# Last stage of a quantised feed-forward kernel: tiles turned by DMA in place of TensorE, outputs added in DRAM, w_down quantised earlier

## The chip, the cores and the metric

One core of one Trainium2 chip. The metric is the time of the whole kernel on the device in microseconds (us). Durations below come from one profiled execution, whose span runs from the first to the last instruction.

## The reference

Input x has 2048 rows of 512 columns. With `xn = layernorm(x)` the result is `x + xn @ (w_attn * mask).T + ffn(xn)`. The FFN is what matters here (hidden width 1376):

```
xq, wg, wu = qdq(xn[:, up_index]), qdq(w_gate[:, up_index]), qdq(w_up[:, up_index])   # last 128 columns kept
h   = silu(xq @ wg.T) * (xq @ wu.T)                       # 2048 x 1376
hq  = qdq(h[:, down_index]);  wd = qdq(w_down[:, down_index])   # last 128 of 1376 kept, 1248 quantised
out = hq @ wd.T * out_scale + xn @ lr_A @ lr_B
```

`qdq` takes one scale for the tensor, s = max|v|/(448*6), which needs all of `h` before any of it can be quantised; then a scale for each block of 16 columns, and rounds the quotient to the levels 0, 0.5, 1, 1.5, 2, 3, 4, 6.

## The kernel before, in words

The rows are 16 tiles of 128 (t = 0 to 15). Every product runs in float16 as three matmuls (high*high, high*low, low*high; `three`, L463 to L465), each operand being split into a high and a low half. The five engines each run one list of instructions in the order written here, and meet at semaphores; there is no planner.

**h.** The hidden width is cut into chunks c = 0, 1, 2 of 512, 512 and 352 columns. `gate_up(c, t, p)` on TensorE computes gate and up products of one chunk and tile (24 matmuls) into two PSUM banks; `silu` on ScalarE (L1385) reads the gate bank, `h_mult` on VectorE (L1021) multiplies with the up bank and writes h to SBUF, `h_max` (L1027) takes the maxima of blocks of 16. The running number of a chunk and tile is u = 16c + t; product u waits until h_mult has done u-2. Loop `pair1` runs chunk 1, two tiles per turn; in its first 6 turns it also quantises the last gate/up weight tiles, and it takes the block maxima of chunk 0 beside chunk 1 (two per turn of the loop).

**w_down.** While chunk 2 runs (u = 32 to 47), w_down is quantised in four parts c: TensorE turns 11 blocks of 128x128 float32 (`turn`, L454) into banks 5 to 7, VectorE does head (maxima, clip, inverse, scaled: L726, L733, L738, L748), shifted, level, dequantised (L758, L765, L777), ScalarE the square between them (`magic`, L795), TensorE turns the 11 blocks back (`turn_groups`), ScalarE takes the high halves (L1465) and VectorE the low halves (L1154). Four products of chunk 2 lie between the two turnings of each part. The low halves of part 3 are put off into the last stage.

**Last stage.** The largest |h| is reduced on VectorE (L1178, L1180), then over the partitions by GpSimd (L371), and scalars follow (L1191 to L1196). Then per tile t:

- VectorE: clip (L733), inverse (L738), `scaled` (quotient h*6/scale, three pieces, L748), all for t+2; `shifted` (L758), `level` (L765) of t; three low halves of t-1 out of PSUM (L1221); `result` of t-2 (L1230: PSUM product times a scalar plus `acc`).
- ScalarE: `b_kept` (128 columns, L1475), square (L795), three high halves out of PSUM (L1483).
- GpSimd: `dequantised` (level times block scale, L410).
- TensorE: `b_turn` turns 11 blocks of float32 (L454) into banks 2 to 4 or 5 to 7, then `down` runs 33 matmuls of 512 columns into bank t%2.
- SyncE issues the DMAs: it waits until all products of h are done (L327), loads `acc` (x plus attention, stored earlier to `acc_dram`, L316) for t+2 (L330) and stores the output (L334).

```
pe.wait_ge(h_mul, 3 * NT)
b_turn(0, 0)
pe.wait_ge(QD.lo, 3 * KT)
b_turn(1, 1)
down(0, 0)
with pe.Fori(1, NT // 2) as i:
    b_turn(2 * i, 0)
    down(2 * i - 1, 1)
    b_turn(2 * i + 1, 1)
    down(2 * i, 0)
down(NT - 1, 1)
```

Of the kernel before, what the change touches and what calls it, by code (L numbers as in the profile page):

```python
# [47 lines left out]
def ffn_kernel(nc, x, w_attn, mask, w_gate, w_up, w_down, out_scale, lr_a, lr_b, up_index, down_index, out,  # L48
# [22 lines left out]
    NG = 4  # L71
    TG = T // NG

# [7 lines left out]
    with ExitStack() as ctx:  # L81
# [55 lines left out]
        ba = [scratch(FP) for _ in range(3)]  # L137
        bz = [scratch(FP // 2).bitcast(BF16) for _ in range(2)]
        bq = [scratch(FP), None]
        bsmall = [scratch(3 * NBH).rearrange("p (s b) -> p s b", s=3) for _ in range(3)]  # L140
        assert at <= D * CJ[2]
        at = D * CJ[2]
        bq[1] = scratch(FP)

        xt = RX[:, :].bitcast(F16).rearrange("p (k s n) -> p k s n", k=KT, s=2)
        ht = RX[:, 0:2 * FP].bitcast(F16).rearrange("p (b s f) -> p b s f", b=2, s=2)
        accb = [RX[:, 2 * FP + p * D:2 * FP + (p + 1) * D] for p in range(2)]
        outb = [RX[:, 2 * FP + (2 + p) * D:2 * FP + (3 + p) * D] for p in range(2)]
# [25 lines left out]
        flat = ps[:, :, :].rearrange("p b n -> p (b n)")  # L174

# [43 lines left out]
        b_ld = [sem(f"acc_loaded{p}") for p in range(2)]  # L219
        b_st = [sem(f"out_stored{p}") for p in range(2)]  # L220

        class Quant:


            def __init__(self, n):
                self.P = sem(f"{n}_source_ready")
                self.bmax, self.t, self.iq = (sem(f"{n}_{s}") for s in ("bmax", "clipped", "inverse"))
                self.a, self.r = (sem(f"{n}_{s}") for s in ("scaled", "magic"))
                self.w, self.q, self.dq = (sem(f"{n}_{s}") for s in ("shifted", "level", "dequantised"))
                self.kept, self.T = sem(f"{n}_kept"), sem(f"{n}_turned_back")  # L230
                self.hi, self.lo = sem(f"{n}_high"), sem(f"{n}_low")

        QW, QT, QD, QB = Quant("w"), Quant("x"), Quant("d"), Quant("h")
# [30 lines left out]
        wd_stores = [len(range(p, FT, 4)) for p in range(4)]  # L264


        @block.sync
        def _(sp):
# [57 lines left out]
            sp.wait_ge(a_st, 16 * NT)  # L326
            sp.wait_ge(h_mm, 3 * NT)  # L327

            def load(t, p):
                sp.dma_start(accb[p], acc_dram[bass.ds(t, 1)].rearrange("a p d -> p (a d)")).then_inc(b_ld[p], 16)  # L330

            def store(t, p):
                sp.wait_ge(b_out, t + 1)
                sp.dma_start(out_rows[bass.ds(t, 1)].rearrange("a p d -> p (a d)"), outb[p]).then_inc(b_st[p], 16)  # L334
# [7 lines left out]
            for p in range(2):  # L342
                store(NT - 2 + p, p)
# [5 lines left out]
        def _(pool):  # L349
# [95 lines left out]
            def h_scaled_back(t):  # L445
                if t >= 2:
                    pool.wait_ge(QB.T, 3 * (t - 1))
                dequantised(QB, t, ba[t % 3], bsmall[t % 3], NBH, bq[t % 2])
            for t in range(NT):
                h_scaled_back(t)  # L450

# [19 lines left out]
        def _(pe):  # L471
# [92 lines left out]
            def gate_up(c, t, p):  # L564
                n = CH[c][1]
                u = NT * c + t
                bank = (2, 2, 0)[c] + 2 * p
# [90 lines left out]
            with pe.Fori(NW - J1, NT // 2) as i:  # L658
                pair1(i, w=False)


# [10 lines left out]
            for c in range(KT):  # L672
                if c == 0:
                    pe.wait_ge(h_mul, 2 * NT)
# [12 lines left out]
            def down(t, p):  # L687
                pe.wait_ge(QB.lo, 3 * t + 3)
# [8 lines left out]
            def b_turn(t, p):  # L697
                pe.wait_ge(QB.dq, t + 1)
                pe.wait_ge(QB.kept, t + 1)
                turn_groups(QB, bq[p], t, 2 + 3 * p)  # L700

            pe.wait_ge(h_mul, 3 * NT)
            b_turn(0, 0)
            pe.wait_ge(QD.lo, 3 * KT)
            b_turn(1, 1)
            down(0, 0)
# [92 lines left out]
        def _(v):  # L799
# [217 lines left out]
            def h_mult(c, t, p):  # L1017
# [3 lines left out]
                V.scalar_tensor_tensor(out=tile_of(hc[c], t), in0=ps[:, (3, 3, 1)[c] + 2 * p, 0:n], scalar=xu,  # L1021
# [118 lines left out]
            with v.Fori(NW - J1, NT // 2) as i:  # L1140
                pair1(i, w=False)
            h_mult(1, NT - 1, 1)
            for b in bq[0:1]:
                V.memset(b[:, F:FP], 0.0).then_inc(s_zero, 1)
            h_max(1, NT - 1)
# [12 lines left out]

            for c in range(KT):
# [78 lines left out]
            for t in range(1, NT):  # L1238
# [4 lines left out]
                if t >= 2:  # L1243
                    result(t - 2)
# [286 lines left out]
```

## Time and profile before

| | |
|---|---|
| median of 3 runs | 567.11 us (566.81 to 567.15) |
| the profiled execution: its time, its span | 564.84 us, 563.0 us |
| TensorE, VectorE, ScalarE, GpSimd busy | 89%, 77%, 35%, 21% of the span |
| mean granted TensorE clock | 0.972 |
| chain of waits, by engine | TensorE 73%, VectorE 13%, DMA 4%, ScalarE 3%, issue 3% |
| last stage, first clip to last instruction | 407.6 to 563.0 us |

In the profile PE is TensorE's matmuls, PEld its weight loads, DVE VectorE, ACT ScalarE, POOL GpSimd, SP SyncE, and SPq is SyncE's queue of DMA issues. `RH<-ps` means that a tile RH is written from ps (ps is PSUM; RH, RW, RX, RD are the four large SBUF buffers; in the last stage RH is h, RW scratch, RX the turned halves and outputs, RD w_down). "L1021" is a line of the kernel. A view of instructions in order of time merges equal ones (x3 is three of them) and gives their common start and length; the idle time in brackets is that of the engine ahead of the row, with what ended it.

### The profile page before, as it was taken

How to read it: one execution, taken by the hardware profiler on the slowest of the kernel's cores; microseconds unless marked ns; L12 is line 12 of the kernel's file. 1: busy time of each engine (PE TensorE's matmuls, PEld its weight loads, DVE VectorE, ACT ScalarE, POOL GpSimd, SP SyncE). 2: the span in 40 equal slices, each digit the busy share in tenths (PEclk: the TensorE clock that was granted, in tenths of full speed). 3: DMA queues.
4: the chain of work that ended last, by engine and by line, in shares of the span. 5: the costliest groups of instructions: out<-in, count | busy, mean ns of one | idle time of the engine just before them, and what ended most of it. 6: DMA issues, size and time to landing. Idle time of an engine off the chain costs nothing.

```text
span 563.0 us, 8313 instructions
## 1 busy us (share of the span) xinstructions
PE 498.4 (89%) x2734; PEld 283.9 (50%) x2734; DVE 433.8 (77%) x779; ACT 198.4 (35%) x360; POOL 120.6 (21%) x118
## 2 busy tenths in 40 slices
PE   5557469997999999999999989999717999999997
PEld 2335445554555555445444446666514555555553
DVE  2889948878778887755767347878799999999951
ACT  2665434332544444422231103232332442442320
POOL 6720252350222212270000000000013313313310
PEclk9999789999999999999999999999957999999999
DMA  8994789983010000060000000000100221221221
GB/s 264 387 385 163 253 261 363 383 300 145 19 39 20 20 0 0 1 189 17 0 0 0 0 0 2 1 1 0 39 0 0 76 63 50 75 72 40 75 75 38
DMA packets 28232, 53.67 MB, mean 95 GB/s; under 512 B 5456, under 2 KB 10576, under 8 KB 28208
## 3 DMA queue, kind: packets, MB, share of 16 engines
q1 hardware_dynamic: 22816, 34.75, 17.5%
q0 software_dynamic: 5392, 18.62, 10.0%
q8 instruction: 13, 0.21, 0.2%
q14 instruction: 11, 0.09, 0.0%
HBM read 32.19 MB, written 21.17 MB: 95 GB/s over the span
## 4 chain that ended last, share of the span: by engine, by line
PE 73%; DVE 13%; DMA 4%; ACT 3%; issue 3%; POOL 2%; SPq 1%; DVEq 0%; ACTq 0%; POOLq 0%
PE ps L463 20%; PE ps L465 20%; PE ps L464 20%; PE ps L454 11%; DMA RH<-in_L_attn_data_dram 2%; DVE RX L844 1%; DVE amx L840 1%; DMA gate_up_turned_dram<-RH 1%; DVE RW L814 1%; DMA RH<-gate_up_turned_dram,uix 1%; PE ps L560 1%; DVE RH L1021 1%; POOL RH L374 1%; ACT RH L1385 1%; DVE RW L748 1%
## 5 line engine op out<-in xcount | busy, mean ns | idle before, releaser
L463 PE MATMUL ps<-RW,RX 128*128 128x512 f16 (+1 forms) x448 | 161.8, 361 | 0.3 <-DVE RH L1021 0.3
L464 PE MATMUL ps<-RW,RX 128*128 128x512 f16 (+1 forms) x448 | 161.6, 361 | 0.0
L465 PE MATMUL ps<-RW,RX 128*128 128x512 f16 (+1 forms) x448 | 161.5, 361 | 0.0
L454 PE MATMUL ps<-ident,RW 128*128 128x128 f32 x300 | 49.2, 318 | 31.6 <-POOL RW L410 13.1
L1021 DVE SCALAR_TENSOR_TENSOR RH<-ps,sc,RH 128x512 f32 (+2 forms) x48 | 32.7, 681 | 48.9 <-ACT RH L1385 48.9
L463 PE MATMUL ps<-RD,RX 128*128 128x512 f16 x176 | 67.0, 380 | 0.0
L464 PE MATMUL ps<-RD,RX 128*128 128x512 f16 x176 | 67.0, 380 | 0.0
L465 PE MATMUL ps<-RD,RX 128*128 128x512 f16 x176 | 66.9, 380 | 0.0
L465 PEld LDWEIGHTS ps<-RW,RX 128*128 128x128 f16 (+1 forms) x448 | 43.9, 98 | 44.7 <-issue 0.6
L1385 ACT ACTIVATE RH<-ps,sc 128x512 f32 (+2 forms) x48 | 30.7, 641 | 98.6 <-PE ps L465 98.6
L463 PEld LDWEIGHTS ps<-RW,RX 128*128 128x128 f16 (+1 forms) x448 | 43.9, 98 | 41.2 <-DVE RH L1021 1.0
L464 PEld LDWEIGHTS ps<-RW,RX 128*128 128x128 f16 (+1 forms) x448 | 43.9, 98 | 40.6 <-issue 0.3
L454 PEld LDWEIGHTS ps<-ident,RW 128*128 128x128 f32 x300 | 40.5, 163 | 42.2 <-issue 23.6
L1483 ACT ACTIVATE RX<-ps,sc 128x512 f16<-128x512 f32 (+1 forms) x48 | 28.2, 650 | 85.7 <-PE ps L454 85.7
L410 POOL TENSOR_TENSOR RW<-RW 128x1248 f32<-128x1248 f32 x16 | 37.1, 2316 | 98.2 <-DVE RW L765 98.2
L454 PE MATMUL ps<-ident,RH 128*128 128x128 f32 x208 | 34.2, 306 | 14.0 <-ACT RH L1307 8.1
L726 DVE TENSOR_REDUCE small<-ps 128x24 f32<-128x384 f32 (+1 forms) x42 | 26.9, 640 | 24.2 <-PE ps L560 15.9
L371 POOL PARTITION_ALL_REDUCE sc<-sc x7 | 2.4, 375 | 195.8 <-DVE sc L1180 154.1
L454 PEld LDWEIGHTS ps<-ident,RH 128*128 128x128 f32 x208 | 26.9, 157 | 19.7 <-ACT RH L1307 10.2
L1221 DVE SCALAR_TENSOR_TENSOR RX<-ps,sc,RX 128x512 f16<-128x512 f32 (+1 forms) x48 | 30.8, 698 | 0.4 <-ACT RX L1483 0.4
L1343 ACT ACTIVATE qd<-ps 128x128 f32<-128x128 f32 x30 | 8.3, 278 | 63.6 <-DVE qa L748 63.6
L765 DVE SCALAR_TENSOR_TENSOR RW<-RW 128x1248 f32<-128x1248 bf16 x20 | 29.1, 1456 | 0.6
(141 smaller groups left out, 714.4 us busy)
## 6 DMA issues: line engine op xcount, KB each, us to landing
RH<-in_L_attn_data_dram SPq DMA_DIRECT2D x8, 512.0 KB, 10.2
x_turned_dram<-RX SPq DMA_DIRECT2D x16, 256.0 KB, 4.6
gate_up_turned_dram<-RH SPq DMA_DIRECT2D x4, 1024.0 KB, 6.0
acc_dram<-RH SPq DMA_DIRECT2D x16, 256.0 KB, 4.2
RX<-acc_dram SPq DMA_DIRECT2D x16, 256.0 KB, 2.7
out_dram<-RX SPq DMA_DIRECT2D x16, 256.0 KB, 2.0
RD<-in_L_ffn_w_down_dram SPq DMA_DIRECT2D x1, 2752.0 KB, 16.7
gate_up_turned_dram<-RH SPq DMA_DIRECT2D x2, 768.0 KB, 8.1
```

The lines of the kernel that those rows point to most:

```text
L410: g.tensor_tensor(blocks(dst[:, 0:nb * BLOCK]), blocks(a[:, 0:nb * BLOCK]), spread(scales[:, 1, 0:nb], nb), ALU.mult).then_inc(Z.dq, 1)
L454: return nc.tensor.transpose(dst, src, ident[:, :])
L463: nc.tensor.matmul(dst, lh, rh, start=first, stop=False)
L464: nc.tensor.matmul(dst, lh, rl, start=False, stop=False)
L465: return nc.tensor.matmul(dst, ll, rh, start=False, stop=last)
L726: nc.vector.tensor_reduce(self.bmax, blocks(self.src), AX.X, ALU.max, apply_absolute_value=True).then_inc(self.Z.bmax, 1)
L765: nc.vector.scalar_tensor_tensor(out=self.a[:, 0:n], in0=self.z[:, 0:n], scalar=FLOOR, in1=self.a[:, 0:n], op0=ALU.add, op1=ALU.subtract, ...
L1021: V.scalar_tensor_tensor(out=tile_of(hc[c], t), in0=ps[:, (3, 3, 1)[c] + 2 * p, 0:n], scalar=xu, in1=tile_of(hc[c], t), op0=ALU.mult, op1= ...
L1221: V.scalar_tensor_tensor(out=lo, in0=four(ps[:, 2 + 3 * (t % 2) + g, 0:nf * P]), scalar=k6h, in1=hi, op0=ALU.mult, op1=ALU.subtract).then_ ...
L1343: A.activation(dst[:, QX:D], ps[:, bank, QX:D], ACT.Copy, scale=scale).then_inc(Z.kept, 1)
L1385: A.activation(tile_of(hc[c], t), ps[:, (2, 2, 0)[c] + 2 * p, 0:n], ACT.Silu, scale=xg).then_inc(h_silu, 1)
L1483: A.activation(four(ht[:, t % 2, 0, f0 * P:(f0 + nf) * P]), four(ps[:, 2 + 3 * (t % 2) + g, 0:nf * P]), ACT.Copy, scale=k6h).then_inc(QB.h ...
```

## The change

- **Turning by DMA.** In the last stage TensorE turns nothing. ScalarE writes the high half `hr` (`high`) and VectorE the low half `lr` (`low`) of all 1408 columns, in float16 and not yet turned, to SBUF; SyncE turns each with one transposing DMA per tile and half into `ht`. SyncE waits for the product t-2 (`b_mm`) before it issues the two DMAs of t.
- **Quotient in PSUM.** Quotient and shifted value of a tile live in the PSUM banks that the turnings no longer need (`pa`), the level goes to SBUF (`ba`, two buffers). The clips of tiles 1 to 15 are one instruction, in place in `hb`.
- **Output.** `store_acc` writes x plus attention straight into the output in DRAM. `result` moves to ScalarE (product times scalar), and GpSimd issues an accumulating DMA that adds it to the output in DRAM (`add`). The loads of `acc` are gone.
- **First tile in pieces** of 512, 512 and 384 columns, each with its own steps, DMAs and semaphore; VectorE does the dequantising of this tile; `down(0)` starts on the first piece.
- **w_down earlier.** The four parts start after u = 27 (tile 11 of chunk 1, `WD0` = 28), so parts 0 to 3 lie around u = 28 to 43, and u = 44 to 47 follow. The block maxima of chunk 0, tiles 12 to 15, are taken in part 0 ahead of its low halves. Chunk 1 uses banks 0 to 3. The low halves of part 3 are no longer put off. The maxima of `h` are reduced in three parts, the last one over one tile.

Core of the diff (scratch layout, semaphores and renamings left out):

```diff
@@ sync
-                sp.dma_start(acc_dram[bass.ds(t, 1)].rearrange("a p d -> p (a d)"), tile_of(x_raw, t)).then_inc(a_st, 16)
+                sp.dma_start(out_rows[bass.ds(t, 1)].rearrange("a p d -> p (a d)"), tile_of(x_raw, t)).then_inc(a_st, 16)
...
-            sp.wait_ge(h_mm, 3 * NT)
-            load(0, 0)
-            load(1, 1)
-            with sp.Fori(0, NT // 2 - 1) as i:
-                for p in range(2):
-                    store(2 * i + p, p)
-                    load(2 * i + p + 2, p)
...
+            for g, (at, n, _) in enumerate(PIECES):
+                cols = slice(at, at + n)
+                for s, (rows, ready) in enumerate(((hr, QB.hi), (lr, QB.lo))):
+                    sp.wait_ge(ready, g + 1)
+                    sp.dma_start(ht[:, 0, s, cols].rearrange("p (f r) -> p f r", r=P), rows[0][:, cols],
+                                 transpose=True).then_inc(f_T[g], 16)
+            for t in range(1, NT):
+                p = t % 2
+                if t >= 2:
+                    sp.wait_ge(b_mm, t - 1)
+                for s, (rows, ready, done) in enumerate(((hr, QB.hi, b_Th), (lr, QB.lo, b_Tl))):
+                    sp.wait_ge(ready, through(t))
+                    sp.dma_start(ht[:, p, s, :].rearrange("p (f r) -> p f r", r=P), rows[p],
+                                 transpose=True).then_inc(done[p], 16)
@@ gpsimd
+            def add(t):
+                pool.wait_ge(b_out, t + 1)
+                g.dma_start(out_rows[t], outb[t % 2], accum_op=ALU.add).then_inc(b_st[t % 2], 16)
+            pool.wait_ge(a_st, 16 * NT)
+            for t in range(1, NT):
                 h_scaled_back(t)
+                if t >= 3:
+                    add(t - 3)
@@ tensor
             for c in range(KT):
-                if c == 0:
-                    pe.wait_ge(h_mul, 2 * NT)
...
-                for q in range(4):
-                    gate_up(2, 4 * c + q, q % 2)
+                for u in range(WD0 + 4 * c, WD0 + 4 * c + 4):
+                    gate_up(u // NT, u % NT, u % 2)
                 pe.wait_ge(QD.dq, c + 1)
                 pe.wait_ge(QD.kept, c + 1)
                 turn_groups(QD, bq[0], c, 5)
+            for u in range(WD0 + 4 * KT, 3 * NT):
+                gate_up(u // NT, u % NT, u % 2)
...
+            def down(t, p, n):
+                if isinstance(t, int) and t == 0:
+                    pass
+                else:
+                    pe.wait_ge(b_Th[p], 16 * n)
+                    pe.wait_ge(b_Tl[p], 16 * n)
                 if positive(t - 1):
                     pe.wait_ge(b_out, t - 1)
                 for f in range(FT):
+                    if not positive(t) and f % 4 == 0:
+                        pe.wait_ge(f_T[f // 4], 32)
...
-            b_turn(0, 0)
...
-            with pe.Fori(1, NT // 2) as i:
-                b_turn(2 * i, 0)
-                down(2 * i - 1, 1)
-                b_turn(2 * i + 1, 1)
-                down(2 * i, 0)
-            down(NT - 1, 1)
+            down(0, 0, 0)
+            down(1, 1, 1)
+            down(2, 0, 1)
+            with pe.Fori(1, NT // 2 - 1) as i:
+                down(2 * i + 1, 1, i + 1)
+                down(2 * i + 2, 0, i + 1)
+            down(NT - 1, 1, NT // 2)
@@ vector, w_down part c (u = WD0 + 4 * c)
+                h_mults(u + 3)
+                if c == 0:
+                    for t in range(NT - 4, NT):
+                        h_max(0, t)
...
+                d_lows(c)
+                h_maxima(u + 3)
                 if c == 0:
                     v.wait_ge(h_red, 2 * NT)
+                    largest(0, 0, CH[2][0], 0, NT)
+            for u in range(WD0 + 4 * KT, 3 * NT):
+                h_mults(u)
+                h_maxima(u)
@@ vector, last stage
+            def low(t, cols):
+                p = t % 2
+                return V.scalar_tensor_tensor(out=lr[p][:, cols], in0=bq[p][:, cols], scalar=k6h, in1=hr[p][:, cols],
+                                              op0=ALU.mult, op1=ALU.subtract)
...
+            clip(0, 1)
+            inverse(0)
+            v.wait_ge(h_rec, 1)
+            for (at, _, _), part in zip(PIECES, hcols(0)):
+                quotient(0, part, at).then_inc(QB.a, 1)
+            clip(1, NT)
+            first_levels(0)
+            first_levels(1)
+            first_low(0)
+            first_levels(2)
+            first_low(1)
             b_scaled(1)
+            first_low(2)
             b_scaled(2)
+            b_shift(1)
             for t in range(1, NT):
-                b_levels(t)
-                b_lows(t - 1)
+                b_level(t)
+                if t + 1 < NT:
+                    b_shift(t + 1)
                 if t + 2 < NT:
                     b_scaled(t + 2)
-                if t >= 2:
-                    result(t - 2)
+                b_low(t)
@@ scalar, last stage
+            b_magic(2)
+            for t in range(1, NT):
+                b_high(t)
+                if t + 1 < NT:
+                    b_kept(t + 1)
                 if t + 2 < NT:
                     b_magic(t + 2)
+                if t >= 2:
+                    result(t - 2)
```

`b_high(t)` waits for the dequantised tile t (`QB.dq`) and for the DMA of the high half of t-2; `b_low(t)` for `b_high(t)` and the DMA of the low half of t-2; `result(t)` on ScalarE for the product t and the output DMA of t-2.

## Rows read from the trace of the kernel before

**Rows 1.** The page: busy time and share of each engine.

```profile
PE 498.4 (89%) x2734; PEld 283.9 (50%) x2734; DVE 433.8 (77%) x779; ACT 198.4 (35%) x360; POOL 120.6 (21%) x118
```

**Rows 2.** Busy time by stretch: ends, length, engines (instructions), granted clock, DMA share, GB/s.

```profile
406.00:409.00 3.00, 0.00 (x0) 0.00 (x0) 2.28 (x12) 0.31 (x1) 0.38 (x1) 0.97 0.15 59
409.00:412.00 3.00, 0.00 (x0) 0.00 (x0) 2.93 (x7) 1.44 (x2) 0.00 (x0) 0.50 0.00 0
...
428.00:430.00 2.00, 2.00 (x9) 0.78 (x7) 1.97 (x2) 2.00 (x4) 0.00 (x0) 0.67 0.00 0
...
444.30:452.60 8.30, 8.30 (x47) 4.45 (x45) 8.20 (x12) 3.07 (x5) 2.32 (x1) 1.00 0.17 63
```

**Rows 3.** TensorE in order of time: start, length, instruction, idle before.

```profile
351.66 1.61 PE L454 MATMUL ps<-ident,RD 128*128 128x128 f32 x11 [0.66 <-DVE RD L1154]
...
418.11 2.58 PE L454 MATMUL ps<-ident,RW 128*128 128x128 f32 x11 [13.14 <-POOL RW L410]
425.72 2.58 PE L454 MATMUL ps<-ident,RW 128*128 128x128 f32 x11 [5.03 <-issue]
...
559.26 0.38 PE L465 MATMUL ps<-RD,RX 128*128 128x512 f16 x1
```

**Rows 4.** Why TensorE sat idle before its turnings, 290 to 432 us: total, times.

```profile
  DVE RD L1154: 2.0, 3
  DVE RH L1021: 1.7, 1
```

**Rows 5.** VectorE in order of time, 312 to 406 us.

```profile
312.38 0.69 DVE L962 SCALAR_TENSOR_TENSOR RW<-ps,RW 128x512 f16<-128x512 f32 x1 [2.86 <-ACT RW L1337]
...
318.56 1.86 DVE L1027 TENSOR_REDUCE hb<-RH  x3
...
404.39 0.58 DVE L1021 SCALAR_TENSOR_TENSOR RH<-ps,sc,RH 128x352 f32<-128x352 f32 x1 [1.77 <-ACT RH L1385]
...
405.56 0.52 DVE L1178 TENSOR_REDUCE amx<-hb 128x1 f32<-128x352 f32 x1
```

**Rows 6.** VectorE: the clip of tile 0, with GpSimd idle.

```profile
407.58 0.32 DVE L733 TENSOR_SCALAR RW<-hb,sc 128x78 f32<-128x78 f32 x1
```

**Rows 7.** DMA issues: destination, source, count, KB each, median us from issue to landing.

```profile
RX<-acc_dram SPq DMA_DIRECT2D x16, 256.0 KB, 2.7
out_dram<-RX SPq DMA_DIRECT2D x16, 256.0 KB, 2.0
...
w_down_turned_dram<-RW SPq DMA_DIRECT2D x6, 256.0 KB, 7.6
```

**Rows 8.** One tile of the last stage on VectorE, ScalarE and GpSimd, in order of time.

```profile
495.54 1.45 DVE L758 SCALAR_TENSOR_TENSOR RW<-RW 128x1248 f32<-128x1248 bf16 x1
497.03 1.46 DVE L765 SCALAR_TENSOR_TENSOR RW<-RW 128x1248 f32<-128x1248 bf16 x1
498.40 1.93 DVE L1221 SCALAR_TENSOR_TENSOR RX<-ps,sc,RX 128x512 f16<-128x512 f32 x3
500.25 0.76 DVE L733 TENSOR_SCALAR RW<-hb,sc 128x78 f32<-128x78 f32 x1
501.04 0.64 DVE L738 RECIPROCAL RW<-RW 128x78 f32<-128x78 f32 x1
501.71 1.60 DVE L748 SCALAR_TENSOR_TENSOR RW<-RH,RW 128x512 f32<-128x512 f32 x3
...
496.61 1.25 ACT L795 ACTIVATE RW<-RW 128x1248 bf16<-128x1248 f32 x1
...
498.63 2.32 POOL L410 TENSOR_TENSOR RW<-RW 128x1248 f32<-128x1248 f32 x1 [6.03 <-DVE RW L765]
```

**Rows 9.** GpSimd issuing DMAs of its own, and VectorE at that time.

```profile
68.12 3.28 POOL L374 DMA_INDIRECT RH<-gate_up_turned_dram,uix  x1 [4.34 <-DMA gate_up_turned_dram<-RH]
71.70 0.94 POOL L374 DMA_INDIRECT RH<-gate_up_turned_dram,uix  x1 [0.30 <-issue]
...
68.00 2.35 DVE L923 SCALAR_TENSOR_TENSOR RW<-RW,sc 128x2048 f16<-128x2048 f32 x1
```

More of the change, by code:

```diff
@@ L71, in ffn_kernel @@
     NG = 4
+    WD0 = 2 * NT - 4
     TG = T // NG
@@ L1139, in _ @@
             low2(2, NW - 1, 6)
[L1140 to L1145, printed above, removed]
+            h_mult(1, WD0 - NT - 1, 1)
+            h_max(1, WD0 - NT - 1)
+            v.wait_ge(h_mul, WD0)
+            V.memset(bq[0][:, F:FP], 0.0).then_inc(s_zero, 1)
             v.wait_ge(s_dsc, 5)
@@ L1197, in _ @@
             v.wait_ge(s_hsc, 4)
-            def b_tile(t):
-                parts = [tile_of(hc[c], t)[:, 0:min(n, QH - at)] for c, (at, n) in enumerate(CH)]
-                return Tile(v, QB, t, parts, NBH, loh, hih, None, ba[t % 3], bz[t % 2], bq[t % 2], bsmall[t % 3],
-                            bmax=hb[:, bass.ds(t, 1), 0:NBH].rearrange("p a b -> p (a b)"))
-            def b_scaled(t):
-                if t >= 3:
-                    v.wait_ge(QB.dq, t - 2)
-                new = b_tile(t)
-                new.clip(wait=False)
-                new.inverse()
-                new.scaled()
@@ L1212, in b_levels @@
-            def b_levels(t):
-                now = b_tile(t)
-                now.shifted()
-                now.level()
-            def b_lows(t):
-                for g, (f0, nf) in enumerate(GROUPS):
-                    v.wait_ge(QB.hi, 3 * t + g + 1)
-                    hi, lo = (four(ht[:, t % 2, s, f0 * P:(f0 + nf) * P]) for s in range(2))
-                    V.scalar_tensor_tensor(out=lo, in0=four(ps[:, 2 + 3 * (t % 2) + g, 0:nf * P]), scalar=k6h,
-                                           in1=hi, op0=ALU.mult, op1=ALU.subtract).then_inc(QB.lo, 1)
@@ new lines, in inverse, with quotient @@
+            def inverse(t):
+                v.wait_ge(h_clip, 1 if t == 0 else 2)
+                V.reciprocal(rec[t % 3], hb[:, t, 0:NBH]).then_inc(h_rec, 1)
+            def quotient(t, part, at):
+                n = part.shape[-1]
+                b = at // BLOCK
+                return V.scalar_tensor_tensor(
+                    out=blocks(pa[t % 2][:, at:at + n]), in0=blocks(part), scalar=LEVEL,
+                    in1=spread(rec[t % 3][:, b:b + n // BLOCK], n // BLOCK), op0=ALU.mult, op1=ALU.mult)
@@ new lines, in shift, with levels @@
+            def shift(t, cols):
+                a = pa[t % 2][:, cols]
+                return V.scalar_tensor_tensor(out=a, in0=bz[t % 2][:, cols], scalar=FLOOR, in1=a, op0=ALU.add,
+                                              op1=ALU.add)
+            def levels(t, cols):
+                return V.scalar_tensor_tensor(out=ba[t % 2][:, cols], in0=bz[t % 2][:, cols], scalar=FLOOR,
+                                              in1=pa[t % 2][:, cols], op0=ALU.add, op1=ALU.subtract, reverse1=True)
@@ new lines, in b_scaled, with b_shift, b_level @@
+            def b_scaled(t):
+                inverse(t)
+                v.wait_ge(h_rec, t + 1)
+                for (at, _, _), part in zip(PIECES, hcols(t)):
+                    m = quotient(t, part, at)
+                m.then_inc(QB.a, 1)
+            def b_shift(t):
+                v.wait_ge(QB.r, through(t))
+                shift(t, slice(0, QH)).then_inc(QB.w, 1)
+            def b_level(t):
+                v.wait_ge(QB.w, through(t))
+                if t >= 2:
+                    v.wait_ge(QB.dq, through(t - 2))
+                levels(t, slice(0, QH)).then_inc(QB.q, 1)
@@ new lines, in b_low @@
+            def b_low(t):
+                p = t % 2
+                if t == 2:
+                    for g in range(3):
+                        v.wait_ge(f_T[g], 32)
+                elif t > 2:
+                    v.wait_ge(b_Tl[p], turns(t - 2))
+                v.wait_ge(QB.hi, through(t))
+                low(t, slice(0, FP)).then_inc(QB.lo, 1)
+            clip(0, 1)
[3 more added lines that the diff above has]
+                quotient(0, part, at).then_inc(QB.a, 1)
@@ L1460, in _ @@
                 magic(act, QD, c, QH, bz[0], ba[0])
-                for q in range(4):
-                    silu(2, 4 * c + q, q % 2)
+                for u in range(WD0 + 4 * c, WD0 + 4 * c + 4):
+                    silus(u)
                 for g, (f0, nf) in enumerate(GROUPS):
@@ new lines, in high, with b_high @@
+            def high(t, cols):
+                return A.activation(hr[t % 2][:, cols], bq[t % 2][:, cols], ACT.Copy, scale=k6h)
+            def b_high(t):
+                p = t % 2
+                if t == 2:
+                    for g in range(3):
+                        act.wait_ge(f_T[g], 32)
+                elif t > 2:
+                    act.wait_ge(b_Th[p], turns(t - 2))
+                act.wait_ge(QB.dq, through(t))
+                act.wait_ge(QB.kept, t + 1)
+                high(t, slice(0, FP)).then_inc(QB.hi, 1)
```

213 lines of the change are left out of this document (119 added, 94 removed).

## The prediction

> **What bounds the kernel now.** The page comes first: TensorE is busy for 89% of the span and VectorE for 77% [rows 1], a mean over stages, so I went on to the busy time by stretch. In the last stage one tile takes 8.3 us, in which TensorE is busy throughout at full clock, VectorE for 8.2, ScalarE 3.1, GpSimd 2.3, and the DMA engines for 17% (the last of these rows) [rows 2]. Two engines are full there. TensorE's 8.3 us are 33 matmuls of 512 columns at a start-to-start of 0.2155 us, 7.1 us, and 1.2 us of float32 turnings. Between the last product of h (TensorE ends near 405) and the first `down` (428) it mostly stands still, at half clock from 409 on (first two of the same rows), with idle times of 13.14 and 5.03 us [rows 2, 3].
>
> **w_down from u = 28 on.** Four effects; all times are of TensorE.
> (1) The wait for h_mul that stood before part 0 goes: 1.7 us [rows 4]. In its place the part waits for the low halves of the last gate/up weight, which end at 312.38 + 0.69 = 313.1 [rows 5], while TensorE is through with that weight at about 311.6. That is 1.5 us: net -0.2.
> (2) Between parts 0 and 1 TensorE needs the low halves of part 0; so far such a wait cost about 0.66 us, three times [rows 3, 4]. Now four maxima of chunk 0 stand ahead of them on VectorE, 0.6 us each (1.86 for three) [rows 5]: +2.4. silu and h_mult there work on 512 columns rather than 352 (0.58 for 352 [rows 5]; by width +0.26, both overlap a little): +0.3. The later start of the next head adds 0.2. Sum +2.9.
> (3) Part 3 is turned back ahead of the last four products, no longer behind the last: +1.2, now on the path. Its low halves lie beside these products and cost nothing there; without that cover they would be 1.7.
> (4) The last reduction covers one tile instead of sixteen: 0.52 [rows 5] becomes about 0.15: -0.4.
> Total +3.5. The first clip moves from 407.6 [rows 6] to 411.1.
>
> **The first tiles.** From that clip, on VectorE: clip and inverse 1.0, three quotient pieces 1.5, the clip of fifteen tiles (1170 elements; at the pace of the 1.45 us for 1248 it is 1.4, at double pace 0.7; I take 1.3, near the row), three steps on 512 columns at 0.6 each (0.58 times 512/352 less overlap) 1.8, the same for piece two 1.8, low half 0.6: 8.0. The transposing DMA of the piece then has to land; the trace has no such DMA, the nearest small ones land in 2.0 and 2.7 us [rows 7]; I take 2.3. `down(0)` starts at 421.4, against 428 before. TensorE is at half clock: before, it ran from 425.72 to about 429.3 at half (0.67 over 428 to 430 [rows 2]), 3.6 us, so half of that, 1.8 us, is lost again; down(0) = 7.1 + 1.8 = 8.9, end 430.3. Pieces two and three land meanwhile.
> Tile 1 is late, not tile 0. VectorE after 8.0: levels of piece three 1.0, low half 0.6, quotient of tile 1 with inverse 2.2, low half 0.5, quotient of tile 2 2.2, shift 1.5, level 1.5, sum 17.5. GpSimd 0.1 + 2.32, high halves on ScalarE 0.1 + 1.4 (1.25 times 1408/1248), low halves on VectorE 1.65 (1.45 likewise) [rows 8]: 23.0; landing 2.7: `down(1)` starts at 411.1 + 25.7 = 436.8. The 6.5 us of idle bring the clock down as the wait near 409 did (0.97, then 0.50), 1.8 us more. down(1) ends at 445.7. Before, it ended at 559.5 less 14 products (99.6) and 13 turnings (15.6), 444.3: at this point the new kernel is 1.4 us behind.
>
> **Each later tile.** TensorE loses the 1.2 us of turning, 13 times: 99.6 us for 14 products ends them at 545.3, 14.2 earlier than 559.5 [rows 3]. This holds if nothing else takes over 7.1 us:
> VectorE: level 1.5, shift 1.5 (start-to-start [rows 8]), inverse 0.7, quotient 1.5, low half 1.65: 6.85. It loses the per-tile clip (0.76), the output sum (0.75) and a little of the low halves. PSUM operands I cost as SBUF ones: L748 with a PSUM source and L765 without both take 1.46.
> The loop level, GpSimd, ScalarE, low half: 1.5 + 0.1 + 2.3 + 0.1 + 1.4 + 0.1 + 1.65 = 7.15. It is as long as the product, but starts with slack: the halves of tile t are ready about 3 us before product t-2 ends.
> ScalarE: 1.4 + 0.3 + 1.25 + 0.7 = 3.7. Its new wait (`result(t-2)` for product t-2) holds back `high(t+1)`: 0.7 + 1.4 + 1.65 after that product the halves of t+1 are ready, 3.3 us before they are wanted. GpSimd: 2.3 + 1.25 for the output DMA (0.94 and 0.30) [rows 9]; its wait for `result` holds back the next dequantising, which comes later anyway.
> **The DMAs** are the open price. SyncE may issue the two of tile t only when product t-2 has freed `ht`; behind its wait stand all further ones, and `down(t)` waits for both. Call L the time from the end of product t-2 to both having landed. Product t-1 covers 7.1 us of it; above that every us costs half a us per tile, 7 us in all. Lower end: two plain transfers at the store's pace (256 KB in 2.0 us, here 352 KB each, overlapping), about 4. Upper end from rows: two in series at 7.6 [rows 7], 15.2, which would add 57 us. I take under 7.1, cost 0, because the rows of DMAs issued one or two at a time (2.0, 2.7) are the nearest; the 7.6 stood in a queue behind others. The accumulating DMAs replace a load and a store of equal bytes.
>
> The Trainium skill disagrees with itself about such a DMA, and the rows can't settle it, since none of them transposes. DMA: Bandwidth & Descriptors, section Latency and other measured facts, gives 261 GB/s for a transposing DMA, an estimate of 2.8 us for 2 x 360 kB. VectorE: DVE Perf Modes, section The three transpose paths, gives 1309 ns for one 128x128 block; if 22 blocks went singly, an estimate of 28.8 us for L, and a total near 710 us.
>
> **The end.** Before, 559.5 to 563.0: 3.5 us. Now: result on ScalarE 0.2 + 0.7, issue by GpSimd 1.25, and an accumulating DMA that reads as well as writes: between the store alone (2.0) and load plus store (4.7), 2.9 taken. 5.1, that is +1.6. Span 545.3 + 5.1 = 550.4, 12.6 less than 563.0. The profiled execution took 564.84 in all, the median is 567.11; I take 12.6 off the median: 554.5.
>
> **Rivals.**
> A. The transposing DMAs take the place of the turnings as the bound. L halfway between two plain landings in series (2 x 2.7 = 5.4) and the upper end is 10.3: 3.2 us over, times 7 = 22.4, and 1.5 for the first two tiles: 554.5 + 23.9 = 578.4. The point from which this decides is 12.6/7.5 = 1.7 us over, L = 8.8. For it: two halves per tile on one queue, both behind one wait, no row for this kind. Against it: 83% of the DMA time is free. The block-by-block DMA, with L at 15.2 or more, is its far end: 554.5 + 61 = 615 or more.
> B. GpSimd and VectorE block each other. Rows speak for it: a clip of 78 columns takes 0.76 us and ends with GpSimd's instruction (498.63 + 2.32 = 500.95, clip to 501.01) [rows 8], against 0.32 when GpSimd is idle [rows 6]; and GpSimd's DMA issue took 3.28 us beside a VectorE instruction with two SBUF inputs, against 0.94 [rows 9]. The clip is hoisted out, but quotient and low half have two SBUF inputs, and the output DMAs are issued by GpSimd. If an issue of 0.95 falls into VectorE's or GpSimd's part of the loop each time, it is 8.1 instead of 7.15, over 14 tiles +14 less 3 of slack: 565.5.
> The Trainium skill (SBUF — State Buffer, section Who interferes with whom) has a rule for it: a VectorE instruction with two SBUF inputs contends with a GpSimd instruction that reads SBUF. By that rule the quotient waits for GpSimd's 2.3 us: it would start 0.3 later than I have it, and low still waits for ScalarE, so the sum stays; the trace agrees as to the DMA issue.
> C. The earlier w_down costs nothing, as VectorE takes the four maxima before silu is done: 554.5 - 2.5 - 1.8 (if the clock also holds) = 550.2. Against it: `h_mults(u + 3)` stands ahead of them in VectorE's list.
>
> **Chances.** Forecast 0.58; A around 578 with L from 8.8 to 13: 0.22; its stretch from 7.1 to 8.8 (555 to 567): 0.06; its far end over 600: 0.03; B 0.07; C 0.04. Faster by over 0.2% (1.1 us, about what a measurement of this kernel can tell from no change): forecast, C, most of B and of the short stretch, 0.71. Within 0.2%: 0.03. Slower: 0.26. The range for 8 in 10: down to 548 for C and the bounds of the end (2.0 to 4.7) and of the clip; up to 584, L = 11.1. For the forecast alone it is 550 to 560.
>
> **What would show it.** In the trace after: no L454 rows in the last stage, products starting every 7.1 us with no idle time before them. A: idle time before every second `down`, released by a DMA, and landings of transposing DMAs over 4 us each. B: VectorE rows stretched beside GpSimd's, and products waiting although the DMAs were issued late. w_down: an idle stretch of about 3.5 us between parts 0 and 1, and the first clip at about 411. Clock: half over about 3.6 us at down(0) and at down(1). The forecast is wrong if a product waits for the DMA pair for more than 1.7 us on average over two tiles, or if the first clip comes later than 415.

## The result, and the profile after

| | before | after |
|---|---|---|
| median of 18 runs each, us | 565.57 (562.85 to 567.29) | 560.87 (558.08 to 564.03) |
| ratio, 95% interval | | 0.9924 (0.9903 to 0.9944), -4.3 us |
| profiled execution, its span, us | 564.84, 563.0 | 560.83, 558.9 |
| span less the start of the last gate/up turning | 251.9 | 246.2 |

Faster, as forecast, by a third of the 12.6 us. The last line needs a word. The change first acts behind the last turning of a gate/up weight, at 311.11 before and at 312.70 after. The 1.6 us ahead of it lie in work that both do alike, but for the target of the stores of x plus attention and the PSUM banks of chunk 1. They look like scatter between single executions: the kernel before itself, but for its last store, has this point at 313.70 (experiment 2), and variants of the new kernel have it between 308.26 and 313.32. So below I count from it ("from the mark"). By that the change gives 5.7 us in these two traces; the timed ratio gives 3.2 to 5.5.

The page of the kernel after, against [rows 1] and the DMA rows [rows 7]; the queue lines are packets, MB and share of 16 engines:

```profile
PE 483.2 (86%) x2558; PEld 263.8 (47%) x2558; DVE 416.2 (74%) x727; ACT 204.0 (37%) x348; POOL 131.9 (24%) x133
...
q1 hardware_dynamic: 64416, 37.90, 24.3%
q0 software_dynamic: 7696, 22.81, 15.9%
...
out_dram<-RX POOLq DMA_DIRECT2D x16, 256.0 KB, 4.0
...
RX<-RX SPq DMA_TRANSPOSE x36, 3.8
```

TensorE has 176 matmuls fewer (11 turnings in each of 16 tiles), and is busy for 15 us less. Where it stands still now, in order of time (answers to [rows 3]):

```profile
312.70 0.60 PE L493 MATMUL ps<-ident,qd 128*128 128x128 f32 x4
314.76 1.39 PE L493 MATMUL ps<-ident,RD 128*128 128x128 f32 x11 [1.46 <-issue]
...
341.41 1.60 PE L493 MATMUL ps<-ident,RD 128*128 128x128 f32 x11 [3.33 <-DVE RD L1186]
...
423.61 0.59 PE L502 MATMUL ps<-RD,RX 128*128 128x512 f16 x1 [14.27 <-DMA RX<-RX]
...
440.19 0.59 PE L502 MATMUL ps<-RD,RX 128*128 128x512 f16 x1 [6.86 <-DMA RX<-RX]
...
543.09 0.38 PE L502 MATMUL ps<-RD,RX 128*128 128x512 f16 x1 [0.35 <-issue]
...
549.99 0.38 PE L504 MATMUL ps<-RD,RX 128*128 128x512 f16 x1
```

Between `down(1)` (440.19) and `down(15)` (543.09) no product waits over 0.22 us for anything. The stretches (columns as in [rows 2]): `down(0)` and the first 5.5 us of `down(1)` run at half clock, then everything at full clock, with the DMA engines busy for 85% of the time, where they were for 17%. The last stretch is the end, with nothing moving:

```profile
421.00:427.00 6.00, 3.39 (x9) 1.19 (x10) 5.86 (x13) 2.15 (x4) 0.00 (x0) 0.50 0.42 85
...
441.00:449.00 8.00, 8.00 (x28) 3.22 (x27) 7.51 (x9) 4.14 (x6) 3.31 (x2) 0.71 0.50 92
470.00:540.00 70.00, 70.00 (x327) 31.70 (x325) 58.20 (x57) 30.30 (x37) 29.05 (x19) 1.00 0.85 137
...
555.00:558.00 3.00, 0.00 (x0) 0.00 (x0) 0.00 (x0) 0.00 (x0) 0.00 (x0) 0.50 0.00 0
```

The clips of VectorE, against [rows 6]:

```profile
412.81 0.32 DVE L1250 TENSOR_SCALAR hb<-hb,sc 128x78 f32<-128x78 f32 x1
...
415.36 0.92 DVE L1250 TENSOR_SCALAR hb<-hb,sc 128x1170 f32<-128x1170 f32 x1
```

One tile, against [rows 8]. The loop is L1269 on VectorE, L476 on GpSimd, L1585 on ScalarE, L1274 on VectorE, back to the next L1269: 7.18 us from 492.16 to 499.35 (the next L1274), beside a product of 7.1:

```profile
492.16 1.69 DVE L1274 SCALAR_TENSOR_TENSOR RX<-RW,sc,RX 128x1408 f16<-128x1408 f32 x1 [0.20 <-ACT RX L1585]
493.77 1.45 DVE L1269 SCALAR_TENSOR_TENSOR RW<-RW,ps 128x1248 f32<-128x1248 bf16 x1
495.13 1.46 DVE L1265 SCALAR_TENSOR_TENSOR ps<-RW,ps 128x1248 f32<-128x1248 bf16 x1
496.50 0.63 DVE L1254 RECIPROCAL RW<-hb 128x78 f32<-128x78 f32 x1
497.16 1.98 DVE L1259 SCALAR_TENSOR_TENSOR ps<-RH,RW 128x512 f32<-128x512 f32 x3
...
497.76 1.47 ACT L1585 ACTIVATE RX<-RW,sc 128x1408 f16<-128x1408 f32 x1 [3.84 <-issue]
...
495.37 2.31 POOL L476 TENSOR_TENSOR RW<-RW,hb 128x1248 f32<-128x1248 f32 x1 [4.05 <-DVE RW L1269]
497.64 0.87 POOL L481 DMA_DIRECT2D out_dram<-RX  x1
```

The end. The last accumulating DMA is issued at 551.45; SyncE, which waits for its landing, is through at 555.5. But GpSimd's DRAIN, the row that closes an engine's list of instructions, takes 7.24 us, counted from the start of that last DMA issue, and ends at 558.7:

```profile
550.47 0.69 ACT L1603 ACTIVATE RX<-ps,sc 128x512 f32<-128x512 f32 x1 [6.95 <-PE ps L504]
...
551.45 0.86 POOL L481 DMA_DIRECT2D out_dram<-RX  x1 [6.78 <-ACT RX L1603]
...
L82 POOLq DRAIN  x1: 7242/7242/7242, 551.4 to 551.4; - x1
...
L82 SPq DRAIN  x1: 13/13/13, 555.5 to 555.5; - x1
```

The same instruction was there before, as long, but beside TensorE's last products: GpSimd's work ended 20 us ahead of the span's end. That drain ends 5.1 us after GpSimd's last arithmetic (539.76 + 2.31), and GpSimd issued no DMA in that stage.

```profile
L81 POOLq DRAIN  x1: 7419/7419/7419, 539.7 to 539.7; - x1
```

**Where 6.9 us went.** From the mark the forecast was -12.6 and the trace shows -5.7. Start of `down(1)`: 1.8 later than forecast. From there to the end of the last product (550.2): 110.0 against 108.5, 1.5 more. From there to the end of the span: 8.7 against 5.1, 3.6 more.

### The profile page after: what moved, and what is told of

It is laid out like the page before. It is cut to its first block, busy times and chain, and to the rows that moved or that the text cites. A ratio compares the mean times of both kernels' runs of the same rounds, so it can differ in the third digit from the quotient of the medians.

```text
span 558.9 us, 7773 instructions
## 1 busy us (share of the span) xinstructions
PE 483.2 (86%) x2558; PEld 263.8 (47%) x2558; DVE 416.2 (74%) x727; ACT 204.0 (37%) x348; POOL 131.9 (24%) x133
## 4 chain that ended last, share of the span: by engine, by line
PE 68%; DVE 15%; DMA 5%; ACT 4%; issue 4%; POOL 2%; SPq 1%; DVEq 0%; POOLq 0%; ACTq 0%
PE ps L502 20%; PE ps L504 20%; PE ps L503 20%; PE ps L493 7%; DMA RH<-in_L_attn_data_dram 2%; DVE RX L878 1%; DVE amx L874 1%; DMA gate_up_turned_dram<-RH 1%; DVE RW L848 1%; DMA RH<-gate_up_turned_dram,uix 1%; PE ps L599 1%; DVE ps L1259 1%; POOL RH L401 1%; DVE RH L1055 1%; ACT RH L1479 1%
## 5 line engine op out<-in xcount | busy, mean ns | idle before, releaser
L502 PE MATMUL ps<-RD,RX 128*128 128x512 f16 x176 | 68.8, 391 | 21.5 <-DMA RX<-RX 21.1
L503 PE MATMUL ps<-RD,RX 128*128 128x512 f16 x176 | 68.7, 391 | 0.0
L504 PE MATMUL ps<-RD,RX 128*128 128x512 f16 x176 | 68.6, 390 | 0.0
L476 POOL TENSOR_TENSOR RW<-RW,hb 128x1248 f32<-128x1248 f32 x15 | 34.6, 2309 | 76.8 <-DVE RW L1269 76.8
L1585 ACT ACTIVATE RX<-RW,sc 128x1408 f16<-128x1408 f32 (+2 forms) x18 | 24.1, 1338 | 63.7 <-issue 38.4
L760 DVE TENSOR_REDUCE small<-ps 128x24 f32<-128x384 f32 (+1 forms) x42 | 26.8, 639 | 23.5 <-PE ps L599 15.9
L502 PEld LDWEIGHTS ps<-RD,RX 128*128 128x128 f16 x176 | 17.6, 100 | 44.5 <-issue 25.0
L493 PE MATMUL ps<-ident,RW 128*128 128x128 f32 x124 | 24.9, 355 | 13.8 <-ACT RW L1364 8.0
L493 PEld LDWEIGHTS ps<-ident,RH 128*128 128x128 f32 x208 | 27.4, 159 | 19.2 <-ACT RH L1401 10.6
L1274 DVE SCALAR_TENSOR_TENSOR RX<-RW,sc,RX 128x1408 f16<-128x1408 f32 (+2 forms) x18 | 27.4, 1520 | 9.5 <-ACT RX L1585 9.4
L1259 DVE SCALAR_TENSOR_TENSOR ps<-RH,RW 128x512 f32<-128x512 f32 (+1 forms) x48 | 30.5, 693 | 0.6
## 6 DMA issues: line engine op xcount, KB each, us to landing
RH<-in_L_attn_data_dram SPq DMA_DIRECT2D x8, 512.0 KB, 10.7
```

What stands on the lines that cost most here:

```text
L476: g.tensor_tensor(blocks(bq[t % 2][:, 0:QH]), blocks(ba[t % 2][:, 0:QH]), spread(hb[:, t, 0:NBH], NBH), ALU.mult).then_inc(QB.dq, 1)
L493: return nc.tensor.transpose(dst, src, ident[:, :])
L502: nc.tensor.matmul(dst, lh, rh, start=first, stop=False)
L503: nc.tensor.matmul(dst, lh, rl, start=False, stop=False)
L504: return nc.tensor.matmul(dst, ll, rh, start=False, stop=last)
L760: nc.vector.tensor_reduce(self.bmax, blocks(self.src), AX.X, ALU.max, apply_absolute_value=True).then_inc(self.Z.bmax, 1)
```

## The experiments

Ratios are to the kernel before, timed on the same chip, with 95% intervals; the kernel after stands at 0.9924.

**1. The end without GpSimd.** SyncE loads the partial outputs of tiles 14 and 15, VectorE adds them, SyncE stores them; GpSimd's last work is the add of tile 13.

```diff
-            for t in range(NT - 3, NT):
-                add(t)
+            add(NT - 3)
...
+                V.scalar_tensor_tensor(out=outb[p], in0=ps[:, p, :], scalar=sdh, in1=accb[p], ...)
...
+                sp.dma_start(out_rows[NT - 2 + p], outb[p]).then_inc(b_end, 16)
```

> Edit of the changed kernel: tiles 14 and 15 go out as before the change (SyncE loads x plus attention, VectorE multiplies and adds, SyncE stores); tiles 0 to 13 still by GpSimd's accumulating DMA. In the changed kernel the last product ends at 550.4 and the span at 558.9, with GpSimd's closing drain running from 551.4 to 558.7 and the output landed at 555.3. Theory (the drain behind a DMA of GpSimd's holds the end): the end shrinks from 8.5 to about 3.5 us, the time falls by 5 us, ratio to before about 0.983. Rival (only the longer issue and landing of the accumulating DMA count, the rest of the end is there with any queue): falls by 2 to 3 us, and the span still ends over 3 us after the landing.

0.9854 (0.9827 to 0.9881), 556.92 us. The last matmul starts at 549.07, the span is 552.9: 3.8 us behind it, instead of 8.9 (before: 3.7). From the mark the span is 4.8 us shorter than after's, by the ratios 4.0, where 5 were expected. The drain takes 8.02 us beside the products:

```profile
549.65 0.75 DVE L1358 SCALAR_TENSOR_TENSOR RX<-ps,sc,RX 128x512 f32<-128x512 f32 x1 [6.81 <-PE ps L514]
...
L82 POOLq DRAIN  x1: 8024/8024/8024, 535.8 to 535.8; - x1
```

The end of the kernel after was GpSimd's. How much of it the accumulation takes, and how much comes with GpSimd as the issuer of any last DMA, the next one parts.

**2. The kernel before, its last store issued by GpSimd**, as a plain store, with nothing accumulated.

```diff
-                store(NT - 2 + p, p)
+            g.dma_start(out_rows[NT - 1], outb[1]).then_inc(b_end, 16)
```

> Edit of the kernel before: the store of tile 15 is issued by GpSimd instead of SyncE, a plain DMA, nothing accumulated. Theory (a closing drain of about 7.2 us on GpSimd behind any DMA of its own): the span ends 7.2 us after that issue begins, about 5 us later than before. Rival (the long end of the changed kernel comes from accumulating): a drain of under 3 us, the span 1 us longer.

One run, 571.17 beside 568.53. From the last matmul (561.66) to the span's end (569.3): 7.6 instead of 3.7. The drain is 5.92 us here, and the plain store has landed 3.1 us before it ends:

```profile
563.23 0.74 POOL L453 DMA_DIRECT2D out_dram<-RX  x1 [18.75 <-DVE RX L1233]
...
L81 POOLq DRAIN  x1: 5916/5916/5916, 563.2 to 563.2; - x1
L81 SPq DRAIN  x1: 13/13/13, 566.0 to 566.0; - x1
```

The drain was expected nearer to the 7.2 of the kernel after, and the end 5 us later; it is 3.9 (3.7 by the span from the mark). So of the 5.2 us by which the end grew, 3.9 come with GpSimd as the last issuer. The other 1.3 are the later landing of the accumulating DMA, 3.8 us from its issue against 2.5 for this store. In both traces the drain ends 3.4 us after the landing, and in all twelve traces in which GpSimd issues a DMA last it ends 3.1 to 3.4 us after it, however long that took: a DMA that lands in 2.5 us has a drain of 5.92, one that lands in 7.6 (second kernel of 8) one of 10.70. Whether GpSimd would end a kernel as late with arithmetic as its last work, no run shows.

**3. Maxima of chunk 0 ahead of the silu wait.** The four `h_max(0, t)` go to places of part 0 where VectorE stands idle.

```diff
+                if c == 0:
+                    for t in range(NT - 4, NT - 2):
+                        h_max(0, t)
                 h_mults(u + 2)
                 h_maxima(u + 2)
-                h_mults(u + 3)
                 if c == 0:
-                    for t in range(NT - 4, NT):
+                    for t in range(NT - 2, NT):
                         h_max(0, t)
+                h_mults(u + 3)
```

> Edit of the changed kernel: the four block maxima of chunk 0, tiles 12 to 15, are spread over the idle times of VectorE ahead of silu in part 0 of w_down, no longer between silu and the low halves of the part. Theory (they hold TensorE up by 2.4 us at the second part): the idle time of 3.33 us there becomes about 0.9, the time falls by 2.5 us. Rival (VectorE has no free time ahead, or the wait is ScalarE's): idle time stays over 2.5, time unchanged within 1 us.

0.9870 (0.9835 to 0.9905). The idle time between parts 0 and 1 falls from 3.33 to

```profile
339.45 1.61 PE L493 MATMUL ps<-ident,RD 128*128 128x128 f32 x11 [0.96 <-DVE RD L1186]
```

and the first clip comes 97.7 us from the mark instead of 100.1, as expected: the maxima were the price.

**4. Tile 0 whole.** One quotient, one pair of transposing DMAs, as for every other tile.

```diff
-            for g, (at, n, _) in enumerate(PIECES):
-                cols = slice(at, at + n)
-                for s, (rows, ready) in enumerate(((hr, QB.hi), (lr, QB.lo))):
...
-            for t in range(1, NT):
+            for t in range(NT):
```

> Edit of the changed kernel: tile 0 of the last stage is no longer cut in pieces; its steps are those of every other tile (GpSimd dequantises, one DMA per half). Theory (what counts is tile 1 and the loop behind it, which the pieces delay by VectorE's own dequantising and by the second fall of the clock): down(0) starts 18 us after the first clip instead of 10.8, but down(1) follows it at once, at 27.6 instead of 27.4 after the clip and at full clock; the time falls by about 2.5 us. Rival (the pieces bring what they were put in for, an earlier start of TensorE): the time rises by 3 to 7 us.

0.9873 (0.9849 to 0.9896). `down(0)` starts 18.1 us behind the clip instead of 10.8, and the last product still comes 2.2 earlier (128.05 us behind it instead of 130.28), because nothing waits at `down(1)`:

```profile
430.58 0.59 PE L496 MATMUL ps<-RD,RX 128*128 128x512 f16 x1 [21.57 <-DMA RX<-RX]
```

The pieces give TensorE a product 7 us sooner, and lengthen the work for tile 1 on VectorE. From the mark the whole span is 1.8 us shorter, by the ratios 2.9; 2.5 were expected.

**5. w_down beside chunk 2 again**, with the low halves of the last part put into tile 0.

```diff
-    WD0 = 2 * NT - 4
+    WD0 = 2 * NT
...
             first_low(1)
+            d_lows(KT - 1)
```

> Edit of the changed kernel: w_down is quantised beside chunk 2 again (parts after u = 31), its last low halves put off into tile 0 of the last stage, as before the change. Theory (the earlier start costs 3.6 us of TensorE's order and saves 1.7 of VectorE's in the last stage): the first clip comes 3.6 us earlier relative to the loop before, down(1) about 1.7 us later after it; the time falls by about 2 us. Rival (the earlier start pays): the time rises by 1 us or more.

0.9870 (0.9849 to 0.9892). The clip comes 4.6 us earlier from the mark (95.5), `down(1)` 29.0 instead of 27.4 behind it; the span from the mark is 2.9 shorter, where 2 were expected. So the early start of w_down costs about 3 us net. It does not even earn the wait of 1.7 us that stood before part 0 [rows 4]: that wait is absent in this late variant as well, where part 0 starts at 332.44 without idle time, since the change also took out the instruction that waited, `pe.wait_ge(h_mul, 2 * NT)`.

**6. One more transposing DMA per tile** (2 to 15): the high half turned a second time into columns that nobody reads.

```diff
+                    if s == 0 and t >= 2:
...
+                        sp.dma_start(hx[:, :].rearrange("p (f r) -> p f r", r=P), rows[p],
+                                     transpose=True).then_inc(b_Tx, 16)
```

> Edit of the changed kernel: for tiles 2 to 15 the high half is turned a second time, into a scratch buffer that nobody reads, between the DMAs of the high and the low half. In the changed kernel the DMA engines are 85% busy in the last stage, 2 us of the 7.1 per tile for each transposing DMA and 2 for the output DMA. Theory (the margin of the DMAs is about 1 us per tile): 8 us per tile are needed now, products wait at every tile, the last stage grows by 11 to 15 us. Rival (the share of busy time overstates what the engines do, there is room as the forecast had it): under 3 us.

One run, 572.63 beside 568.53; the span from the mark is 11.3 longer than after's. The DMA engines are busy for 96%, and nearly every product waits:

```profile
470.00:540.00 70.00, 62.44 (x284) 26.84 (x282) 57.74 (x57) 29.98 (x36) 28.84 (x20) 1.00 0.96 165
```

The period becomes 8.06 us (from 458.28 to 555.01 in twelve). In the kernel after the DMAs aren't the bound, but they lie close below it: three turnings take its place, two don't. What of the DMAs it is stays open. The added one shares the engines, and it also stands ahead of the low half on SyncE's queue, which it holds for a median of 2.07 us; that alone would put L, the time from the end of product t-2 to both having landed, from under 6 us to about 7.8, past the 7.1 of one product (an estimate from these rows).

**7. TensorE kept at full clock** by 28 matmuls between `down(0)` and `down(1)`, whose result `down(1)` overwrites.

```diff
+            for _ in range(28):
+                nc.tensor.matmul(ps[:, 1, :].rearrange("p (c d) -> p c d", c=KT), ident16[:, :], wd[:, 0, :, 0, :],
+                                 start=True, stop=True)
```

> Edit of the changed kernel: between down(0) and down(1), where TensorE stands idle for 6.9 us, 28 matmuls of 512 columns run into the bank that down(1) then overwrites, 6.0 us of work that nobody reads. down(1) now starts at full clock, 2.6 us less for it. Theory (the loop level, GpSimd, ScalarE, low half at 7.18 us and the landing of its DMAs set the last product anyway, and had used up the lead that the slow down(1) gave them): products wait a little at several tiles, the last one starts under 1 us earlier, time unchanged within 1 us. Rival (the clock's 2.6 us come off the end): the time falls by 2 us or more.

0.9922 (0.9890 to 0.9953), no gain that these intervals could tell from nothing (they leave some 2 us either way). Two of the ten executions took 556.83 and 557.80 us, the other eight 561.25 to 563.97; the trace is of one of the eight, and what sets the two apart is not known. `down(1)` runs at full clock, 7.12 us from start to start instead of 9.79, and what it wins is waited for later:

```profile
440.95 0.38 PE L502 MATMUL ps<-RD,RX 128*128 128x512 f16 x1 [1.58 <-DMA RX<-RX]
456.24 0.39 PE L502 MATMUL ps<-RD,RX 128*128 128x512 f16 x1 [0.88 <-DMA RX<-RX]
...
544.21 0.38 PE L502 MATMUL ps<-RD,RX 128*128 128x512 f16 x1 [1.76 <-issue]
```

Up to the start of `down(14)` 1.0 of the 2.7 us is left: 1.05 went at `down(3)`, and 0.5 in four small waits at later tiles, as a loop of 7.18 us would take it from products of 7.12. At tile 15 the products then wait 1.4 us longer than in the kernel after, and the last one ends 0.4 later, counted from `down(1)`. That last wait is not the clock's doing alone: experiment 3, with the slow `down(1)`, has 1.29 there (see 9).

**8. Together.** First experiments 1, 3 and 4 in one kernel:

> The edits of the tail (tiles 14 and 15 stored by SyncE), of the maxima (spread over part 0) and of tile 0 (whole) together on the changed kernel. Alone they moved the span by 4.8, 2.4 and 1.8 us against the same point of the loop before. Theory (they lie one behind another on the path): 9 us below the changed kernel, ratio to before about 0.977. Rival (they overlap, as the DMAs have under 1.5 us of margin per tile): 6 us or less, ratio over 0.981.

0.9725 (0.9694 to 0.9755), 550.4 us: the version that beats both, the kernel before by 15.6 us and the kernel after by some 11, by the ratios; 9 were expected. It was timed again with 9:

> The kernel with all three edits once more, as the neighbour of the one that holds the add back. Expected at a ratio of 0.970 to 0.975 to before, as in its first runs (0.9725), with 2 to 3 us of idle time ahead of the last product.

0.9725 (0.9708 to 0.9743). In the profile of the first, the last product waited 2.66 us for the DMAs of tile 15, in the second 0.51. The span from the mark is 6.5 us shorter than after's in the first, the slowest execution of its six, and 9.2 in the second:

```profile
538.86 0.38 PE L506 MATMUL ps<-RD,RX 128*128 128x512 f16 x1 [2.66 <-issue]
```

```profile
538.42 0.38 PE L506 MATMUL ps<-RD,RX 128*128 128x512 f16 x1 [0.51 <-issue]
```

Then experiments 1, 4 and 5 (w_down late instead of the maxima spread):

> As the kernel with all three edits, but with w_down beside chunk 2 again and its last low halves in tile 0, instead of the spread maxima. With the maxima spread the earlier start costs 1.2 us of turning on TensorE and what is left of the wait; undone it costs 1.7 us of low halves on VectorE in the last stage. Theory: equal within 1.5 us to the kernel with the three edits, ratio about 0.977. Rival (the earlier start pays once its maxima are spread): 1.5 to 3 us slower than that.

0.9751 (0.9713 to 0.9789), no different from the first. Either edit mends the same 3 us.

**9. The add of tile 13 held until tile 15 is turned**, on top of the first of 8.

```diff
+            pool.wait_ge(b_Tl[1], turns(NT - 1))
             add(NT - 3)
```

> The kernel with all three edits, and GpSimd issues the accumulating DMA of tile 13 only when both halves of tile 15 have been turned. In the kernel without this, the adds of tiles 12 and 13 were issued at 527.6 and 530.2, the DMAs of tile 15 landed after 6.0 us instead of 3.8, and TensorE stood idle for 2.66 us ahead of the last product. Theory (the two kinds of DMA share the engines, and the add takes its time from the turning): the wait ahead of the last product falls to under 1.2 us, the time by 1.5 us or more against the kernel with three edits run beside it. Rival (the late landing has another cause, such as SyncE's own order): the wait stays over 2 us.

0.9722 (0.9699 to 0.9744), the same as without it: the gain that was expected isn't there. Its profiled execution has no wait at tile 15, but the repeat without the hold hardly had one either, so these two traces don't test the theory. Over all traces there is a pattern. With the hold the two DMAs of tile 15 land in 3.7 and 4.0 us; in the nine other traces with two per tile one of them always takes 5.5 or more (in the first kernel of 8 both, 8.0 and 7.7, and not the 6.0 of the expectation). Where the adds of tiles 12 and 13 are issued some 2.5 us apart (four traces), the last product waits 1.3 to 3.2 us; where they are 3.0 or more apart (five), 0.6 at most. That fits adds and turnings that hinder each other, but it is a coincidence of times, as no run set the distance.

## Why the forecast was right in sign and wrong in size

Of the 12.6 us forecast, 5.7 came in the traces. Of the 6.9 that are missing, 3.6 lie at the end, 1.8 at the start of `down(1)` and 1.5 in the products behind it.

- **The end** is the step that failed. The sum "result on ScalarE 0.2 + 0.7, issue by GpSimd 1.25", plus 2.9 for the landing, was 5.1; it let the span end with the landing and put at nothing, without a reason, what GpSimd does behind its last instruction. For the data in flight it was right: they land at about 555.3, 5.1 us behind the products (550.2). What was left out is 3.4 us of drain, to 558.7; experiments 1 and 2 show that GpSimd as the last issuer brings it. It stood in the trace before, 7.4 us long, at a place where it cost nothing.
- **The signs** that the prediction named for its being wrong didn't come: the first clip is at 412.8, not past 415, and no product waits 1.7 us for its pair of DMAs. None of them looked at the end, or at a late `down(1)`. The 560.9 us lie just above the 550 to 560 given for the forecast alone.
- **w_down**: forecast 3.5, measured 3.6 (clip 100.11 from the mark against 96.47). The idle time between parts 0 and 1 was to be about 3.5 and is 3.33; the wait before part 0 was to be 1.5 and is 1.46. Experiment 3 shows the largest term, the maxima (2.4 of 2.4). Terms (3) and (4), forecast at 0.8 together, are left with 1.2 (3.6 less the two waits). Rival C is out.
- **down(0)**: 10.3 behind the clip forecast, 10.8 measured; the piece's low half ends at 421.03 (8.2 against 8.0), then 2.6 to TensorE's start against 2.3 taken. That 8.0 was so near is partly luck: the clip of fifteen tiles takes 0.9 instead of 1.3, the six steps 4.1 instead of 3.6. It ran at half clock for 4.7 us, not 3.6, which costs nothing, as TensorE stands idle behind it.
- **down(1)**: 25.7 forecast, 27.4 measured. Its low half ends 23.5 behind the clip instead of 23.0: the level of tile 1 ends at 17.8 instead of 17.5, GpSimd at 20.3, the high half on ScalarE at 21.8. The quotient of tile 3, which stands ahead of the low half on VectorE and takes 1.98 us beside GpSimd's instruction, against 1.60 where GpSimd stands still (tiles 0 to 2, and [rows 8]), ends no later than ScalarE does, so its stretch costs nothing here; that GpSimd is the cause of the stretch rests on this coincidence alone. Then 3.9 instead of 2.7 to TensorE's start, the largest part of the 1.8: the nearest rows, plain DMAs, were not near enough. At half clock it ran for 5.5 us, not 3.6: 2.7 lost instead of 1.8.
- **Each later tile**: right. No turning is left, and the period is 7.12 us (7.1 forecast), the loop 7.18 (7.15 forecast). Of the 1.5 us over the forecast, 0.9 come from the clock at `down(1)`, 0.5 from tile 15 (7.64 us from `down(14)` to `down(15)`) and 0.1 from all the others. Experiment 7 says how the first two go together: the clock's part, given back, was taken by waits for the halves (1.6 of 2.7 up to `down(14)`) and by the longer wait at tile 15. It was a sum of limits, of which only the larger counts.
- **Rival A** (the transposing DMAs bound): false for two per tile, since no product waits between `down(1)` and `down(15)`. L, from the end of product t-2 to both landed, is about 5.4 to 5.9 us, under the 7.1 that cover it. But it was near: 85% of the DMA time is taken, where the prediction leaned on "83% of the DMA time is free" before, and the third turning of experiment 6 is enough to make products wait. The block-by-block price that the Trainium skill allows (VectorE: DVE Perf Modes, The three transpose paths; estimate 28.8 us for L) is refuted: L is under 6, and a DMA of 11 blocks, 352 KB, lands in 3.8.
- **Rival B** (GpSimd and VectorE block each other): the stretch is there, 0.4 us on the quotient, but VectorE then still waits 0.20 us for ScalarE, so the loop doesn't feel it, as the forecast said of its own sum. GpSimd's DMA issues take 0.87 us, not 3.28 [rows 9].
- **What stays open**: 1.6 us ahead of the mark between two single executions, why the DMAs of tile 15 are late in some, and what makes the drain last some 3 us past the landing.

## What to carry to other kernels

Before the last output is given to another engine or queue, look in the trace for what that engine does behind its last instruction: here a closing drain that was hidden became the end of the kernel. Starting the first tile sooner gained nothing, as it made the second late; price the first product that no longer waits, not the first one. Where two limits lie within 1% of each other, as the product (7.12) and the loop (7.18) here, time given back to one of them (the clock) was waited for at the other.

## What the runs showed of the hardware that was not expected

- GpSimd's closing drain takes 5.9 to 10.7 us from the start of its last DMA issue, and its end follows the landing of that DMA by 3.1 to 3.4 us in twelve traces (5.92 us long behind a plain store that lands in 2.5; 7.24, 8.02, 10.35 and 10.70 behind accumulating ones that land in 3.8, 4.9, 7.2 and 7.6). It was 7.42 also before, where GpSimd's last instruction was arithmetic, 5.1 of it behind that instruction.
- A transposing DMA of 352 KB within SBUF holds SyncE's queue for a median of 1.58 us (1.29 to 1.90) and lands in 3.8 (3.5 to 5.7; up to 8.5 at tile 15 of the kernels of 8). Two of them and one accumulating DMA of 256 KB per 7.12 us make the engines 85% busy, although only 137 GB/s are moved.

```profile
L369 SPq DMA_TRANSPOSE RX<-RX x30: 1288/1579/1902, 434.6 to 537.3; - x30
```

- An accumulating DMA of 256 KB lands in 4.0 us, against 2.0 for SyncE's store alone and 2.7 for its load [rows 7], and 2.5 for GpSimd's plain store of experiment 2.
